# Causal attention with the mask added in VectorE's maximum, exponentials written in runs of 32, one buffer of reciprocals

## What was changed

- The causal mask is no longer added by a matmul. VectorE's maximum becomes one tensor_tensor_reduce per head, which adds a bf16 mask over the head's whole width, negates, writes the scores back in place in PSUM and gives the negated maximum; ScalarE's exponential takes them with scale -1. There are 256 of these in place of 192 reductions.
- The exponentials are written in contiguous runs of 32; before, neighbours went to four places in turn. The order of the keys within a block changes with it, and the copy of the transposed values is permuted to match.
- inv_b has one buffer in place of two, so the load for a tile waits for the scaling of the tile before it. The scaling walks its operands in another order.
- The unit matrix is loaded second, behind the first tile of x, instead of behind four loads of x and two of weights.
- The lists of steps are ordered anew on every engine.

```diff
-INV_BUFS = 2
+INV_BUFS = 1
     ("DMA", "first"): """
-        x0' K0' x1' K1' x2' x3' e0' K2' K3' L0' m0' c0' n0' D0' I0' D1' J0' D2' L1' D3' D4'""",
+        x0' e0' x1' K0' x2' K1' x3' K2' K3' m0' c0' L0' L1' n0' L2' L3' D0' D1' D2' D3' I0' J0' I1' D4' D5'
+        J1' I2' D6'""",
...
-        causal_b = sb("causal_b", [P, P], BF16)
+        mask_b = sb("mask_b", [P, SEQ], BF16)
...
             def score(banks, g, u, nxt):
-                if first_step(g) and u == 0:
-                    pe.wait_ge(const_made, 3)
...
-                        nc.tensor.matmul(to, qT_lo[:, h, q_rows], kT_hi[:, c0:c1], start=False, stop=c1 < width)
-
-                    last = nc.tensor.matmul(ps_s[:, s, at + t * P:at + width], eye_b[:, 0, :], causal_b[:, :],
-                                            start=False, stop=True)
+                        last = nc.tensor.matmul(to, qT_lo[:, h, q_rows], kT_hi[:, c0:c1], start=False, stop=True)
...
             def copy_vT(banks, g, half, nxt):
-                nc.scalar.copy(rope_a[:, n % 2, HALF:2 * HALF], ps_s[:, banks["P", n][0], BANK:2 * BANK]).then_inc(vT_copied, 1)
+                to = rope_a[:, n % 2, HALF:2 * HALF].rearrange("d (i k c) -> d i k c", i=KT, c=QUADS)
+                src = ps_s[:, banks["P", n][0], BANK:2 * BANK].rearrange("d (i c k) -> d i k c", i=KT, c=QUADS)
+                nc.scalar.copy(to, src).then_inc(vT_copied, 1)
...
             def exponentials(banks, g, u, nxt):
-                act.wait_ge(max_done, NU * G + u + 1)
-                to = prob_unit(u).rearrange("p (c h j k) -> p h j k c", c=QUADS, h=heads, k=QUAD)
+                act.wait_ge(max_done, HU * G + heads_before(u))
+                to = prob_unit(u).rearrange("p (c h j k) -> p h j c k", c=QUADS, h=heads, k=QUAD)
...
-                    src = ps_s[:, s, at:at + (t + 1) * P].rearrange("p (j k c) -> p j k c", c=QUADS, k=QUAD)
-                    nc.scalar.activation(to[:, i], src, ACT.Exp, bias=neg_max[:, c:c + 1],
+                    src = ps_s[:, s, at:at + (t + 1) * P].rearrange("p (j c k) -> p j c k", c=QUADS, k=QUAD)
+                    nc.scalar.activation(to[:, i], src, ACT.Exp, bias=neg_max[:, c:c + 1], scale=-1.0,
                                          accum_out=row_sum[:, c:c + 1]).then_inc(exp_done, 1)
...
             def bf16_constants():
-                nc.vector.tensor_copy(causal_b[:, :], causal_f).then_inc(const_made, 1)
+                nc.vector.memset(mask_b[:, 0:SEQ - P], 0.0)
+                nc.vector.tensor_copy(mask_b[:, SEQ - P:SEQ], causal_f).then_inc(const_made, 1)
...
             def row_max(banks, g, u, nxt):
+                dve.sem_inc(dve_turns, 1)
-                c = (REP * t + h0) % 16
-                if heads > 1:
-                    src = bank[:, 0:heads * apart(u)].rearrange("p (h k) -> p h k", h=heads)[:, :, 0:(t + 1) * P]
-                else:
-                    src = bank[:, scores_at(t):scores_at(t) + (t + 1) * P]
-                nc.vector.tensor_reduce(neg_max[:, c:c + heads], src, AX.X, ALU.max, negate=True).then_inc(max_done, 1)
+                for i in range(heads):
+                    c, at, width = (REP * t + h0 + i) % 16, i * apart(u) + scores_at(t), (t + 1) * P
+                    scores = bank[:, at:at + width]
+                    nc.vector.tensor_tensor_reduce(scores, scores, mask_b[:, SEQ - width:SEQ], -1.0, 3.0e38, ALU.add, ALU.min,
+                                                   neg_max[:, c:c + 1]).then_inc(max_done, 1)
...
             def scale_out(g, t, nxt):
-                src = ps_o[:, t % OUT_BANKS, :].rearrange("p (a h q) -> p h a q", a=QUADS, h=REP)
-                inv = inv_b[:, t % INV_BUFS, :].rearrange("p (a q h) -> p h a q", a=QUADS, h=REP)
-                nc.vector.tensor_tensor(o_sb[:, :].rearrange("p (h a q) -> p h a q", a=QUADS, h=REP), src, inv,
-                                        ALU.mult).then_inc(o_scaled, 1)
+                to = o_sb[:, :].rearrange("p (h a q) -> p a h q", a=QUADS, h=REP)
+                src = ps_o[:, t % OUT_BANKS, :].rearrange("p (a h q) -> p a h q", a=QUADS, h=REP)
+                inv = inv_b[:, t % INV_BUFS, :].rearrange("p (a q h) -> p a h q", a=QUADS, h=REP)
+                nc.vector.tensor_tensor(to, src, inv, ALU.mult).then_inc(o_scaled, 1)
```

More of the change, by code:

```diff
@@ L79 @@
     ("TensorE", "first"): """
-        N0' N1' N2' N3' N4' N5' P0' N6' P1' N7' P2' P3' S0' U0' S1' S2' S3' P4' S4' S5' O0' S6'""",
+        N0' N1' N2' N3' N4' N5' P0' N6' P1' N7' P2' U0' P3' S0' P4' S1' S2' S3' S4' S5' P5' S6' U1' S7' O0'
+        O1' O2' S8' S9' S10'""",
     ("TensorE", "body"): """
-        S7 P5 O1 O2 U1 W0 O3 S8 S9 O4 S10 S11 O5 W1 O6 S12 S13 W2 S14 O7 O8 O9 S15 S16 S17 O10 O11 W3 O12
-        O13 O14 S18 S19 P0' O15 O16 S20 S21 O17 S22 O18 O19 O20 S23 P1' O21 W4 O22 O23 O24 P2' O25 O26 O27
@@ L84 @@
-        P3' O28 S0' U0' O29 O30 O31 W5 S1' S2' O32 S3' P4' O33 O34 O35 W6 S4' S5' O0' W7 S6'""",
+        W0 O3 O4 O5 S11 W1 S12 O6 S13 O7 O8 W2 O9 S14 S15 S16 O10 O11 S17 W3 O12 S18 O13 O14 S19 P0' S20 O15
+        O16 S21 O17 S22 O18 O19 O20 S23 P1' O21 O22 W4 O23 O24 P2' O25 O26 O27 P3' O28 S0' O29 U0' O30 O31
+        W5 P4' S1' O32 O33 S2' W6 S3' O34 O35 S4' S5' P5' W7 S6' U1' O0' S7' O1' O2' S8' S9' S10'""",
     ("TensorE", "last"): """
-        P5 O1 S7 U1 O2 O3 S8 S9 S10 S11 W0 S12 O4 O5 W1 S13 S14 O6 O7 W2 S15 O8 O9 S16 X0 O10 O11 O12 O13
@@ L87 @@
-        O14 S17 S18 S19 W3 X1 S20 S21 S22 O15 O16 O17 O18 S23 W4 O19 O20 X2 O21 O22 O23 O24 O25 X3 O26 O27
-        W5 G0 W6 O28 O29 G1 H0 H1 G2 O30 O31 O32 O33 O34 O35 G3 H2 W7 G4 H3 H4 G5 G6 H5 H6 G7 H7""",
+        W0 S11 O3 S12 O4 O5 W1 O6 S13 O7 O8 S14 O9 X0 W2 S15 S16 S17 O10 S18 S19 W3 X1 O11 O12 O13 O14 O15
+        S20 S21 S22 S23 X2 O16 O17 O18 W4 O19 O20 O21 O22 O23 O24 O25 G0 X3 W5 O26 O27 G1 O28 O29 H0 G2 O30
+        O31 W6 O32 G3 O33 O34 O35 H1 W7 H2 G4 H3 H4 G5 G6 H5 H6 G7 H7""",
@@ L89 @@
     ("ScalarE", "first"): """
-        K0' K1' N0' N1' K2' N2' K3' N3' N4' L0' N5' N6' C0' N7' U0' C1' C2' V0' S0' S1' S2' S3' C3' E0' S4'
-        S5' O0'""",
+        K0' K1' N0' K2' N1' N2' K3' N3' L0' N4' N5' N6' N7' C0' L1' U0' C1' V0' C2' S0' C3' S1' S2' S3' L2'
+        C4' L3' S4' E0' S5' U1' E1' E2' V1' C5' S6' O0' S7' E3'""",
     ("ScalarE", "body"): """
-        L1 C4 E1 E2 S6 L2 L3 U1 S7 E3 E4 C5 V1 E5 K0' S8 O1 S9 E6 S10 E7 O2 E8 K1' S11 E9 K2' S12 S13 E10
-        E11 S14 E12 O3 E13 E14 S15 K3' S16 S17 S18 E15 E16 E17 E18 S19 E19 E20 S20 S21 O4 E21 S22 E22 E23
@@ L95 @@
-        E24 S23 O5 E25 E26 E27 C0' U0' E28 C1' C2' E29 E30 E31 E32 E33 V0' S0' S1' O6 S2' E34 E35 S3' E0'
-        C3' O7 S4' S5' L0' O0'""",
+        E4 E5 S8 S9 O1 E6 S10 E7 E8 K0' O2 S11 E9 K1' S12 S13 E10 E11 O3 S14 E12 E13 E14 S15 K2' K3' S16 S17
+        S18 E15 E16 S19 E17 E18 O4 E19 E20 S20 S21 E21 E22 E23 S22 E24 E25 E26 C0' E27 S23 O5 C1' C2' E28
+        E29 E30 U0' E31 V0' E32 E33 O6 C3' E34 S0' E35 S1' S2' S3' O7 E0' S4' S5' C4' E1' E2' U1' L0' L1'
+        C5' V1' S6' O0' L2' S7' L3' E3'""",
@@ L97 @@
     ("ScalarE", "last"): """
[L98 to L101, removed]
+        E4 E5 S8 S9 O1 O2 S10 E6 E7 E8 E9 S11 S12 X0 S13 b0 S14 E10 E11 O3 S15 S16 S17 E12 E13 E14 X1 S18
@@ L102 @@
+        E15 S19 E16 O4 b1 E17 E18 S20 S21 E19 E20 S22 E21 b2 E22 b3 X2 d0 E23 E24 E25 S23 d1 E26 O5 E27 E28
+        E29 E30 X3 b4 d2 G0 E31 O6 G1 E32 d3 E33 E34 b5 E35 d4 b6 O7 d5 G2 f0 G3 b7 f1 G4 f2 d6 G5 d7 f3 f4
+        G6 G7 f5 f6 f7""",
     ("VectorE", "first"): """
-        A0' A1' A2' A3' B0' B1' B2' A4' A5' B3' N0' N1' B4' N2' B5' N3' N4' A6' A7' B6' B7' N5' I0' P0' N6'
-        P1' N7' C0' P2' C1' C2' P3' V0' S0' S1' S2' R0' S3' D0' D1' D2' P4' S4' D3' S5' O0' D4' D5'""",
+        A0' A1' A2' A3' B0' B1' B2' A4' A5' B3' B4' B5' N0' N1' N2' N3' A6' A7' B6' B7' N4' I0' N5' P0' N6'
@@ L105 @@
+        P1' C0' N7' P2' C1' C2' V0' P3' S0' D0' P4' S1' S2' S3' D1' C3' D2' R0' S4' D3' C4' S5' R1' D4' P5'
+        D5' S6' R2' S7' O0' V1' C5' D6' D7'""",
     ("VectorE", "body"): """
-        R1 S6 S7 C3 C4 P5 D6 R2 R3 O1 C5 D7 V1 S8 W0 S9 D8 D9 S10 S11 O2 W1 D10 D11 S12 W2 R4 S13 S14 D12
-        D13 O3 S15 S16 D14 D15 S17 R5 D16 D17 S18 S19 O4 D18 P0' R6 S20 D19 W3 S21 S22 D20 D21 O5 S23 P1'
-        D22 D23 R7 C0' W4 P2' C1' O6 C2' P3' V0' S0' S1' D0' W5 S2' S3' D1' R0' D2' D3' P4' O7 S4' W6 S5'
@@ L109 @@
-        D4' O0' D5' W7""",
+        S8 R3 O1 S9 S10 W0 D8 D9 D10 O2 S11 W1 D11 S12 S13 D12 W2 R4 O3 S14 D13 S15 D14 D15 S16 S17 D16 W3
+        S18 D17 D18 S19 O4 R5 R6 D19 P0' S20 S21 S22 S23 D20 O5 P1' D21 D22 D23 C0' P2' W4 C1' C2' R7 O6 P3'
+        V0' W5 S0' C3' D0' S1' P4' S2' D1' S3' D2' W6 O7 D3' S4' S5' R0' R1' D4' D5' P5' R2' C4' S6' V1' O0'
+        S7' C5' D6' W7 D7'""",
     ("VectorE", "last"): """
-        R1 R2 S6 C3 C4 D6 P5 S7 O1 C5 V1 S8 D7 S9 S10 D8 D9 S11 R3 W0 a0 S12 O2 D10 Z0 c0 W1 a1 D11 S13 S14
@@ L112 @@
-        D12 Y0 R4 O3 W2 S15 S16 a2 D13 D14 Y1 X0 c1 D15 D16 S17 S18 S19 c2 W3 a3 D17 X1 D18 O4 D19 S20 R5 R6
```

(33 more changed lines are left out.)

## The program it belongs to

```python
xq, xk, xv = x @ wq, x @ wk, x @ wv            # x is layer-normed; rotary on xq and xk
keys, values = repeat(xk, 4), repeat(xv, 4)
scores = einsum('bhqd,bhkd->bhqk', xq_t, k_t) / sqrt(128)
mask = where(q_idx[None, :] > ..., -inf, 0)    # keys after the query
attn = softmax(scores + mask)
out = einsum('bhqk,bhkd->bhqd', attn, v_t) ; out @ wo
x = x + layernorm(attention(layernorm(x)))
x = x + layernorm(quantised_linear(layernorm(x)))
```

## Baseline

| what | value |
| --- | --- |
| median of 3 runs | 1081.81 us (1080.42 to 1084.05) |
| profiled execution | 1084.87 us, span 1083.1 us |
| TensorE matmul busy | 966.8 us, 89% |
| VectorE busy | 801.8 us, 74% |
| GpSimd busy | 741.3 us, 68% |
| ScalarE busy | 643.2 us, 59% |
| row maximum (L1010), 192 instructions | 177.8 us |
| exponentials (L754), 256 instructions | 325.0 us |
| scaling of the output (L1029), 64 instructions | 68.3 us busy, 43.4 us idle before it, most of it for the reciprocals' DMA |

### Its profile

One profiled execution on the slowest core, in us unless ns is written; L12 is line 12 of the kernel. 1 busy time (PEld: TensorE's weight loads), 2 busy tenths in 40 slices (PEclk: granted clock), 3 DMA queues, 4 the chain that ended last, 5 costly groups with the idle time before them and its releaser, 6 DMA issues.

```text
span 1083.1 us, 16532 instructions
## 1 busy us (share of the span) xinstructions
PE 966.8 (89%) x4528; PEld 760.1 (70%) x4528; DVE 801.8 (74%) x1022; ACT 643.2 (59%) x1053; POOL 741.3 (68%) x574
## 2 busy tenths in 40 slices
PE   3898899999999999899999999999999998766773
PEld 2777678777877777777877787777777776544553
DVE  6777576868677776777686858776777768979885
ACT  3257664777467755776477746775677646546332
POOL 5446676876866685867687686768586766556765
PEclk9989999999999999999999999999999999989897
DMA  5036551555146542665156514653366517333201
GB/s 189 1 84 159 140 145 37 139 160 150 44 114 171 138 96 64 169 153 138 40 143 161 142 44 120 169 144 86 74 166 154 129 45 205 107 87 83 58 20 59
DMA packets 152521, 122.52 MB, mean 113 GB/s; under 512 B 33584, under 2 KB 132144, under 8 KB 152496
## 3 DMA queue, kind: packets, MB, share of 16 engines
q1 hardware_dynamic: 152496, 122.23, 43.9%
HBM read 44.43 MB, written 2.23 MB: 43 GB/s over the span
## 4 chain that ended last, share of the span: by engine, by line
POOL 38%; issue 33%; DVE 11%; PE 11%; DMA 3%; SPq 2%; ACT 2%; POOLq 1%; DVEq 0%; ACTq 0%
POOL pT L862 22%; POOL rope_a L857 6%; POOL oT_lo L867 4%; POOL wqkv_lo L846 3%; PE ps_s L575 3%; PE ps_r L632 2%; POOL wo_lo L850 2%; DVE rounded L1054 2%; SPq L470 1%; DVE prob L1014 1%; DVE neg_max L1010 1%; DVE stats L935 1%; PE ps_s L661 1%; PE ps_s L600 1%; DMA pT<-prob 1%
## 5 line engine op out<-in xcount | busy, mean ns | idle before, releaser
L862 POOL TENSOR_TENSOR pT<-pT,pT_hi 128x512 fp32r<-128x512 f32 x288 | 389.0, 1373 | 179.6 <-ACT pT_hi L764 178.6
L754 ACT ACTIVATE prob<-ps_s,neg_max 128x128 f32<-128x128 f32 (+7 forms) x256 | 325.0, 1318 | 102.1 <-DVE neg_max L1010 84.0
L764 ACT CAST pT_hi<-pT 128x512 fp32r<-128x512 f32 x288 | 171.9, 619 | 149.9 <-PE ps_o L619 119.2
L1014 DVE STREAM_TRANSPOSE prob<-prob 128x768 f32<-128x768 f32 (+4 forms) x192 | 184.4, 969 | 67.6 <-ACT prob L754 67.0
L1010 DVE TENSOR_REDUCE neg_max<-ps_s 128x2 f32<-128x256 f32 (+5 forms) x192 | 177.8, 942 | 37.4 <-PE ps_s L604 36.7
L600 PE MATMUL ps_s<-kT_hi,qT_hi 128*128 128x512 f32 (+3 forms) x384 | 145.7, 379 | 24.3 <-ACT prob L754 19.7
L617 PE MATMUL ps_o<-pT_hi,v_hi 128*128 128x512 f32 x288 | 126.1, 438 | 28.9 <-DVE o_sb L1029 19.3
L867 POOL TENSOR_TENSOR oT_lo<-o_sb,oT_hi 128x512 fp32r<-128x512 f32 x64 | 90.3, 1411 | 79.3 <-ACT oT_hi L770 79.3
L602 PE MATMUL ps_s<-kT_hi,qT_lo 128*128 128x512 f32 (+3 forms) x384 | 134.3, 350 | 0.0
L601 PE MATMUL ps_s<-kT_lo,qT_hi 128*128 128x512 f32 (+3 forms) x384 | 134.3, 350 | 0.0
L575 PE MATMUL ps_s<-xT_hi,wqkv_hi 128*128 128x512 f32 x384 | 124.6, 406 | 0.0
(11 more groups left out here) (95 smaller groups left out, 1627.5 us busy)
## 6 DMA issues: line engine op xcount, KB each, us to landing
pT<-prob SPq DMA_DIRECT2D x192, 128.0 KB, 2.7
pT<-prob SPq DMA_DIRECT2D x192, 96.0 KB, 2.4
inv_b<-inverses SPq DMA_DIRECT2D x64, 256.0 KB, 3.6
pT<-prob SPq DMA_DIRECT2D x128, 112.0 KB, 2.5
pT<-prob SPq DMA_DIRECT2D x128, 80.0 KB, 2.2
stage<-in_L_attn_wq_dram SPq DMA_DIRECT2D x32, 256.0 KB, 3.0
stage<-in_L_attn_wo_dram SPq DMA_DIRECT2D x64, 128.0 KB, 2.6
pT<-prob SPq DMA_DIRECT2D x64, 64.0 KB, 2.1
```

What stands on the lines that cost most here:

```text
L754: nc.scalar.activation(to[:, i], src, ACT.Exp, bias=neg_max[:, c:c + 1], accum_out=row_sum[:, c:c + 1]).then_inc(exp_done, 1)
L764: nc.scalar.copy(by_quad(pT_hi[:, b % HI_BUFS, :]), pT_block(b).bitcast(F32)).then_inc(pT_hi_done, 1)
L862: nc.gpsimd.tensor_tensor(block, block.bitcast(F32), by_quad(pT_hi[:, b % HI_BUFS, :]).bitcast(F32), ALU.subtract).then_inc(pT_lo_done, 1)
L1014: nc.vector.transpose(prob_unit(u), prob_unit(u)).then_inc(prob_turned, 1)
```

## Expected

The prediction took TensorE to set the pace in seven loop bodies: about 6 us a body, some 42 us, plus perhaps 2 us at the start, sum 44 us, gives 1038 us; range 1014 to 1066 us, faster 0.87.

## Timing with the edit

The kernel now needs 1.4% more time.

The changed kernel takes 1096.95 us (1095.2 to 1100.35) against 1081.73 us before: ratio 1.0143, interval 1.0122 to 1.0164. It is slower by 1.4%, where 1038 us was forecast.

What follows compares the result with a forecast made beforehand.

Steps and rivals of the forecast that it cites:

- the condition that the others follow: In the seven loop bodies, the other engines were assumed to keep up as TensorE's work shrinks; no size of its own.
- the mask's term: Loop bodies: removing 31 mask matmuls at 230 ns frees 7.1 us of TensorE, about 6 a body coming out, some 42 us.
- Whatever leaves TensorE shortens the body, as long as the others follow: Seven loop bodies: TensorE, busy 111.0 of 115 us, sets the pace, so removing its work shortens the body.
- VectorE pays 2 to 5 us a body: Fused maximum at about the old pace; extra instructions and accumulation add 2 to 5 us a body, held by 31 idle microseconds.
- the rival in which it takes two passes: Fused maximum takes two passes; VectorE gains over 20 us a body, time ends near 1100 us; slower overall given 0.09.
- Exponentials fall towards 1300 ns and free banks earlier: ScalarE's exponentials of 1024 elements fall from 2139 towards 1300 ns, shortening a unit's way and freeing score banks earlier.
- One buffer may cost a microsecond or two per body: One buffer of reciprocals puts a load between two scalings, a possible wait of a microsecond or two per body.
- Perhaps 2 us at the start: At the kernel's start TensorE sat until 13.95 us for the unit matrix; loading it earlier saves perhaps 2 us.

## Looking back

### Why the prediction was wrong

The prediction was 1038 us, faster, and the kernel is 1.4% slower. The main cause of the slowdown is a part of the change that the prediction gave no term at all: the new lists of steps. With the lists of the kernel before put back, and everything else as changed, the kernel takes 1076.5 us, faster than before by 0.6% (ratio 0.9939, 0.9916 to 0.9961). The new lists cost 20 us, the rest of the change gains some 6. So two steps of the prediction failed: the condition that the others follow, which decided the direction, and the size of the mask's term, which would have put the time above the forecast range even with the old lists.

- **Whatever leaves TensorE shortens the body, as long as the others follow.** With the old lists put back the first half held in direction: TensorE stays the busiest engine at 110.7 of 115 us, and the loop body falls from 116.9 to 115.5 us, 1.4 us where 6 were forecast. The condition failed with the new ones. TensorE is busy for 107.3 of 115 us, with two holes of almost 4 us in each body, the granted clock falls to 0.57 on average over the 5 us behind the first, and the body grows to 120.1 us.
- **What makes the holes.** One DMA queue carries the pieces of probabilities (0.6 us of issue each, 96 in a body), the reciprocals' save and load, and the weights. At the turn between two groups the new lists want all of them together: the queue issues with hardly a pause for 14 us, and VectorE waits 72.9 us in all for reciprocals, 36.5 before. The queue also stands still itself: it waited 45.9 us in all for saved reciprocals to land, 5.2 before. That wait alone doesn't set the time, since it was 56.7 us in a kernel that took 1072.9 us (the one below with both chains relieved). It isn't a matter of these loads' place alone. With them moved ahead in the DMA list the wait fell to 9.2 us and the time only to 1093.9 us, because, by the trace, the queue then stood still 2.75 us between a save and its load, the loads of output weights came late, ScalarE stood 5.3 us at one of them, and TensorE waited for the exponentials behind it. With the reciprocals ahead and the weight loads left out the kernel took 1072.9 us and the body 116.4 us; the same loads left out with the old lists gave nothing (1076.6 us). So the two chains through the queue at the turn, reciprocals and output weights, carry most of the cost of the new lists, 3.7 of the 4.6 us a body, shown by taking both away; the other 0.9 us stays open. How much each chain costs alone isn't settled, since the weight loads weren't taken away alone with the new lists, and the reciprocals weren't moved ahead in the old ones. A repair that moved the weights' steps earlier in four lists ended at 1117.0 us, so it isn't shown either that these lists can be mended by another place of the loads.
- **The mask's price, 7.1 us a body, of which 6 were to come out, some 42 us.** Mis-sized. A matmul's row of 230 ns was read as the time for which it holds TensorE. Matmuls overlap: the next one starts 0.04 us after the mask and is held some 0.09 us, so a mask holds TensorE for about 0.13 us. Of that, too, only a part came out: the kernel before without its masks takes 1072.8 us, so all 256 are worth 10.6 us, a quarter of the 42, and its body falls by 1.1 us. Where the rest went isn't shown. TensorE's busy time fell by 17.0 us both there and after the change. The Trainium skill warns of this ("Trainium Kernel Development and Optimization", Performance Expectations): matmul busy time is a poor measure of how near a kernel is to its limit, because matmuls are pipelined. The trace agrees, with 230 ns of row where the next matmul starts 0.04 us after the mask.
- **VectorE pays 2 to 5 us a body.** It pays 5.8 us a group (46.0 us over eight groups: 189.1 us of passes and 34.7 us of accumulator reads, 177.8 before). The pass is almost as fast as the plain maximum, 1240 against 1204 ns for 1024 elements, so the rival in which it takes two passes was wrong; most of the extra is the read of 135 ns behind each. (The rows of 672 and 1082 ns that the prediction calls products are an addition and a subtraction.) No cost of it shows in the time: with the old lists the fused maximum, the short exponentials and two buffers take 1071.9 us, no more than the old kernel without its masks (1072.8 us).
- **Exponentials fall towards 1300 ns and free banks earlier.** They fell to 1116 ns and ScalarE is busy for 115 us less, but that gain can't be seen in the time: the same two runs, 1071.9 and 1072.8 us, differ by it and by the fused maximum, and are equal within their intervals. Either both are worth next to nothing here, or the gain of the one pays for the other; no run has one without the other.
- **One buffer may cost a microsecond or two per body.** It cost less: with the old lists 4.6 us in all with the rest of the change (1071.9 to 1076.5 us), some 0.6 us a group, and a ratio of 1.0047 (1.0028 to 1.0067) in the kernel before. With the new lists it cost nothing: with two buffers the kernel takes 1096.8 us, and VectorE still waits 72.5 us for reciprocals.
- **Perhaps 2 us at the start.** About right: TensorE's first instruction came 1.7 us earlier, and the first copy of values 2.9 us.

By the runs, from 1082.9 us: masks, fused maximum and short exponentials take off 11.0, one buffer adds 4.6, the new lists add 20.5, which makes 1097.0 us. Against the forecast of 1038 us that is 59 us more: 31 where masks, fused maximum and exponentials took off 11 instead of 42, 20.5 for the lists, 4.6 for the one buffer, and the rest is the 2 us of the start, which the lists' figure holds already, and the spread between sessions. The split depends on the order in which the parts are put in: with two buffers throughout, the new lists add 24.9 us.

### What to carry to other kernels

When a diff reorders fixed lists of steps, treat the order as a change of its own, with its own price and its own run: look up which transfers one queue must issue at the point where the pipeline turns over, and how much independent work the busiest engine has there. If moving one late transfer only moves the stall, look at whether the queue is issuing or standing still at its head, then take all its late transfers away together, and do the same in the other order as a control. Don't price a matmul by its row's duration: the distances between starts bound what it holds, and a run without it shows what it is worth.

### What the runs showed of the hardware

- One issue of a piece of probabilities takes the DMA queue's issuer about 0.6 us (median 603 ns of 768 in the changed kernel), 96 of them some 58 us of a body of 120. In the 14.4 us from 424.6 to 439.0, in which the queue issues with hardly a pause, the DMA engines are busy for 0.41 of the time; so what the loads behind had to wait for there was the issuing rather than the bytes.
- A hole of under 4 us costs TensorE more than itself: from 445.01 to 450.02 us the granted clock averaged 0.57, so most of that stretch ran at the lower of the two levels, 1.2 GHz; matmuls of 512 columns started 0.43 us apart in it, against 0.23 us ahead of the hole.
- Writing the exponentials in runs of 32 instead of to four places in turn, with the scale of -1 that came with it, about halves them, 2139 to 1116 ns for 1024 elements. The Trainium skill ("ScalarE: Activation LUTs", What ACT_TABLE_LOAD costs) gives about 280 ns and 0.833 ns an element for an activation with a bias per partition; by that, as an estimate, it would be 1133 ns, and the trace agrees with it for the runs of 32, not for the scattered writes.
